# One drain on GpSimd in the last expert tile, between its gather and its first scatter

## The edit

In the last of the N_WORK tiles, GpSimd executes one drain instruction after it has issued the two gathers into `acc` and before the wait of its first scatter. A drain holds the engine's queue until every older instruction of that engine has completed. Nothing else is changed.

```diff
                     gather_acc(t, pos)
                     if n + 2 < N_WORK:
                         gather_x(*divmod(n + 2, 3))
+                    if n == N_WORK - 1:
+                        pool.drain()
                     scatter_acc(t, pos)
```

## The program it belongs to

```python
h = jnp.einsum('nc,ech->neh', xf, W1)
g = jnp.einsum('nc,ech->neh', xf, W3)
y = jnp.einsum('neh,ehc->nec', jax.nn.silu(h) * g, W2)
out = jnp.einsum('nec,ne->nc', y, comb)
x = x + out
```

## The kernel as it stood

| | before |
|---|---|
| time, median of 3 (us) | 1525.81 (1523.08 to 1526.02) |
| the profiled execution's own time (us) | 1520.73 |
| its span (us) | 1519.0 |
| PE busy | 1442.4 us, 95% |
| DVE busy | 1084.9 us, 71% |
| ACT busy | 809.2 us, 53% |
| POOL (GpSimd) busy | 542.2 us, 36% |

### Profiler output for the unedited kernel

The page is one execution under the profiler, slowest core; times in us unless marked ns, Lnnn a source line. Parts: engine busy times, 40 slices in busy tenths (PEclk is TensorE's granted clock), DMA queues, the critical chain, the costliest instruction groups (busy, mean ns, idle before and its releaser), DMA issues. The chain is left out here.

```text
span 1519.0 us, 39483 instructions
## 1 busy us (share of the span) xinstructions
PE 1442.4 (95%) x14944; PEld 1288.8 (85%) x14944; DVE 1084.9 (71%) x1939; ACT 809.2 (53%) x1527; POOL 542.2 (36%) x816
## 2 busy tenths in 40 slices
PE   7999999999999999987999998799999999999996
PEld 6888888888888888775778786688999999999995
DVE  3667677777776777754657687787877878788783
ACT  4666666666666666644433434235555555555551
POOL 1222222222222222224866877443333333333332
PEclk9999999999999999998999999799999999999998
DMA  6301110000001001100001114169877878787771
GB/s 234 127 22 30 30 28 23 26 28 28 24 26 28 21 28 29 29 2 1 30 30 37 38 37 156 56 203 318 280 261 236 299 251 271 257 269 255 248 246 43
DMA packets 130734, 174.11 MB, mean 115 GB/s; under 512 B 16953, under 2 KB 89337, under 8 KB 130626
## 3 DMA queue, kind: packets, MB, share of 16 engines
q1 hardware_dynamic: 120242, 145.56, 29.5%
q0 software_dynamic: 10384, 27.05, 4.9%
HBM read 157.18 MB, written 19.06 MB: 116 GB/s over the span
## 5 line engine op out<-in xcount | busy, mean ns | idle before, releaser
L2204 DVE TENSOR_TENSOR split<-raw,split 128x1024 fp32r<-128x1024 f32 x202 | 240.0, 1220 | 6.3 <-ACT split L2145 4.9
L52 PE MATMUL bank<-split_xT,split 128*128 128x256 f32 x768 | 217.3, 283 | 0.6 <-DVE split L2204 0.6
L53 PE MATMUL bank<-split_xT,split 128*128 128x256 f32 x768 | 216.3, 282 | 0.0
L54 PE MATMUL bank<-split_xT,split 128*128 128x256 f32 x768 | 216.3, 282 | 0.0
L2145 ACT CAST split<-raw 128x1024 fp32r<-128x1024 f32 x202 | 203.1, 1048 | 3.6 <-DMA raw<-in_L_ffn_W_dram 3.6
L591 ACT ACTIVATE Pr<-xa_s,nmax 128x257 f32<-128x257 f32 x256 | 118.9, 473 | 125.0 <-DVE nmax L687 124.9
L2165 ACT ACTIVATE sl<-bank 128x256 f32<-128x256 f32 x117 | 44.9, 385 | 242.6 <-PE bank L54 242.6
L52 PE MATMUL xa_s<-split 128*128 128x258 f32 x512 | 150.6, 294 | 1.9 <-DVE split L619 1.9
L52 PEld LDWEIGHTS bank<-split_xT,split 128*128 128x128 f32 x768 | 145.8, 190 | 6.7 <-issue 2.6
L53 PEld LDWEIGHTS bank<-split_xT,split 128*128 128x128 f32 x768 | 145.8, 190 | 3.2
L53 PE MATMUL xa_s<-split 128*128 128x258 f32 x512 | 145.7, 285 | 0.0
(11 more groups left out here) (311 smaller groups left out, 3925.9 us busy)
## 6 DMA issues: line engine op xcount, KB each, us to landing
raw<-in_L_ffn_W_dram SPq DMA_DIRECT2D x207, 512.0 KB, 6.1
raw<-in_ctx_dram SPq DMA_DIRECT2D x64, 256.0 KB, 2.6
out_dram<-x_res SPq DMA_DIRECT2D x16, 256.0 KB
xs<-xn SPq DMA_DIRECT2D x16, 256.0 KB, 2.7
x_res<-in_x_dram SPq DMA_DIRECT2D x1, 3584.0 KB, 18.7
VL<-v_last_rows SPq DMA_DIRECT2D x128, 2.0 KB, 1.5
raw_o<-in_L_xattn_Wo_dram SPq DMA_DIRECT2D x1, 1024.0 KB, 6.3
raw_q<-in_L_xattn_Wq_dram SPq DMA_DIRECT2D x1, 1024.0 KB, 9.4
```

The source lines that it names most:

```text
L52: pe.matmul(out, lh, rh, start=start, stop=False)
L53: pe.matmul(out, ll, rh, start=False, stop=False)
L54: return pe.matmul(out, lh, rl, start=False, stop=stop)
L2204: vW.done(dve.tensor_tensor(lo, raw, hi.bitcast(F32), ALU.subtract), f"p{c}{q}")
```

## Forecast, written ahead of the run

The last tile's end was taken as set by VectorE's last addition, the two scatters and what follows. Nothing added on the path and 4 us removed gave 1525.8 - 4 = 1521.8 us, range 1517.5 to 1526.5 us.

## Measured

The kernel needs nearly the same time, 0.43% less.

The kernel with the drain took 1518.94 us, median of 5 runs (1517.1 to 1519.62), against 1525.81 us (1521.25 to 1526.22, 5 runs) before: a ratio of 0.9957, 95% interval 0.9939 to 0.9975. That is 6.9 us less.

A forecast was written before the change was run, and what follows sets the result against it.

The forecast's parts named there:

- The drain fits into GpSimd's idle time: Last tile, before the first scatter: GpSimd idles 15.06 us, so a drain under 15 us adds nothing to the path.
- The last microseconds are GpSimd settling its indirect DMAs, and this grows with their number: Block's end: 8.1 us without DMA or compute are GpSimd settling indirect DMAs; an earlier drain leaves two for the end.
- My count of some 115: Predicted number of indirect DMAs issued since the last block began, to be settled at its end.
- What it removes is 2 to 7 us, taken as 4: Block's end: removes 2 us (difference of two ends) to 7 us (nearly all of 8.1 us); 4 us taken.
- the comparison of the last 9.4 us with the end of the block before: Settling 26 DMAs took at most about 7.3 us; here 9.4 us after the last issue, at least 2 us more.
- No effect, had the tail been a fixed cost: Block's end: if the tail is fixed, time stays at 1525.8 us; chance of within 0.2% 0.44.
- Slower, had the drain taken 18.8 us: Last tile: drain of twice the 9.4 us tail outlasts idle time by 3.7 us, ending at 1529.5 us; slower 0.04.

## Looking back

### Why the prediction was right, and which term was off

The main cause: at the end of the last block GpSimd's closing drain has to deal with every indirect DMA since its last drain, and all other engines wait for it. What the drain does for each DMA, no run shows. With 123 of them the kernel took 9.38 us from its last scatter's issue to its end; with a drain in the last tile's idle time, which left 2, it took 2.12 us. That difference of 7.26 us agrees with the 6.9 us by which the median fell. With the drain placed earlier, so that 59 or 29 were left, the same stretch was 5.14 and 3.21 us. With the drain put behind the wait for VectorE, out of the idle time, the end was as short (2.16 us), but the kernel was 0.16% slower than without a drain. There the drain took 9.0 us though the data of its DMAs had moved over 12 us earlier, so it is not only a wait for data.

- *The drain fits into GpSimd's idle time: right.* It ran from 1493.9 us for 12.3 us, to 1506.3 us, and VectorE released the first scatter 6 us later. The idle time is 15.06 us with it and without it.
- *The last microseconds are GpSimd settling its indirect DMAs, and this grows with their number: right*, as the kernels with 59 and 29 left show. The drain that closes the first block, with no indirect DMA behind it, ended with the engine's last instruction. It goes by number and not by bytes: 26 DMAs of the block before that move 0.5 MB held their drain 1.1 us past the last landing, 29 that move 7.4 MB held theirs 1.0 us. My count of some 115 had left out the 8 sends at the block's start.
- *What it removes is 2 to 7 us, taken as 4: right in kind, too small.* The term measured 7.26 us, just above the top of that bracket; the 4 us within it were a choice that no row stands behind. The step that failed is the comparison of the last 9.4 us with the end of the block before. I had only an upper bound there, about 7.3 us for 26 DMAs, because VectorE worked until 983.36 us and set that end; I used the bound as if it were the cost, and so got at least 2 us of growth. The drain's own row says more: it started at 970.6 us and took 9.5 us, so it ended at 980.1 us, 4.0 us after GpSimd's last issue (976.06 us) and 3.3 us ahead of VectorE. Against the 9.1 us after the last issue at the end of the kernel (drain ended at 1518.7, last issue at 1509.62 us), the growth was already 5 us in the trace of before.
- *No effect, had the tail been a fixed cost: it is not*, since it fell from 9.38 to 2.12 us. A floor of about 2.1 us is fixed here: 2.12 and 2.16 us in the two kernels that left 2 DMAs, of which 1.9 us are the landing of the last scatter.
- *Slower, had the drain taken 18.8 us: it took 12.3 us*, of which the first 3.4 us run while the last two gathers are still being issued (to 1497.30 us).

The time, 1518.94 us, lies inside 1517.5 to 1526.5 us and 2.9 us under the 1521.8 us predicted; that gap comes from the term above, which was 3.3 us too small. The range held it because its lower end stood for nearly all of the idle end being removed; with a chance of 0.52 for a faster kernel against 0.44 for no change, the prediction left it nearly open whether there would be an effect.

### What to carry to other kernels

Where GpSimd has issued many indirect DMAs, look in the last block for the drain rows of its sequencer, and for a wait of the other engines behind the last landing: here about 0.065 us for each DMA since the last drain, from 29 of them on, and 7.3 us in all. A drain in a late gap of GpSimd's that is longer than the drain itself took nearly all of this off the end; the landing of the last DMA, 1.9 us here, remains. On the path it cost more than it gave back (9.0 against 7.2 us), so the gap has to be read from the trace first. In the middle of the block, with weights being loaded, the drain was dearer than this price: in tile 10, with 64 DMAs behind it, it ended 8.4 us after the last issue; why, stays open.

### What the runs showed of the hardware

- A drain on GpSimd is not a fixed small cost: the closing one took 3.9 us with 2 indirect DMAs behind it and 11.1 us with 123 (2.0 us of either while the last scatter was still being issued), while in the same kernels those of the other engines at that place took 7 ns (SyncE) to 1.7 us (TensorE).
- It does not wait only for data: with 121 DMAs behind it whose bytes had all moved over 12 us before, it took 9.0 us.
- The row of an indirect DMA on GpSimd ends before the data have moved: the last scatter's row ends at 1515.58 us and bytes move until 1516.85 us. The Trainium skill, "Perfetto Trace Analysis", section "DMA Instruction — SWDGE (GPSIMD)", says that the row's end is the end of writing descriptors and not of the transfer; this trace agrees.
- ScalarE's wait of 5.2 us for a remote release, early in the last block, comes and goes between profiled executions; what it is stayed open.
